# Attention kernel: five of eight reciprocal spreads by DMA through DRAM, and the next batch's projections one step earlier

## The diff under test

Of every eight steps' reciprocals only the first three (`SHUFFLED = 3`) are still spread by VectorE's shuffles. For the other five, SyncE's queue stores the whole tile of reciprocals to DRAM once per group and loads each step's two rows back, broadcast over 32 partitions for each head, straight into the slot of `rspread`. The last batch (`g >= STEPS * LAST`) keeps its shuffles. Also, the next batch's `xT` and `qk` projections, their copies and their stores go one step earlier in the programs of TensorE, ScalarE and VectorE (the stacking of q and k too), half of the normalisation of x (`prep_xn`) goes to the last step of the batch before, and the transfers that begin `rows_dram` go from the start to after the third group's loads. The diff, cut to its core:

```diff
+    SHUFFLED = 3
...
+        rinv_dram = nc.dram_tensor("rinv_dram", (2, P, HALF // 2), F32, kind="Internal").ap()
...
+        def shuffles_by(g):
+
+            if g >= STEPS * LAST:
+                return SHUFFLED * (LAST * STEPS // GROUP) + g - STEPS * LAST + 1
+            return SHUFFLED * (g // GROUP) + min(g % GROUP + 1, SHUFFLED)
+
+        def loaded(g):
+
+            return g < STEPS * LAST and g % GROUP >= SHUFFLED
...
         def _(sp):
...
+            def begin_rows():
+
+                sp.wait_ge(consts_ready, CONSTS)
...
+                for r in range(PAIRS + 1):
+                    sp.dma_start(rows_dram[CAP * r:CAP * r + P, :], zeros_and_ones[:, 0:ROW]).then_inc(rows_begun, 16)
+
+            for G in range(LAST * STEPS // GROUP):
+                sp.wait_ge(rinv_ready, G + 1)
+                sp.dma_start(rinv_dram[G % 2], rinv[:]).then_inc(rinv_stored, 16)
+                sp.wait_ge(rinv_stored, 16 * (G + 1))
+                for j in range(SHUFFLED, GROUP):
+                    g = STARTS[G] + j
+                    wait(sp, chunk_added, g - SPREADS + 1)
+                    sp.dma_start(rspread[:, g % SPREADS, :],
+                                 rinv_dram[G % 2].rearrange("(h j c) n -> h j (c n)", h=HEADS, c=2)[:, j:j + 1, :]
+                                 .to_broadcast([HEADS, DH, HALF])).then_inc(rspread_loaded[g % SPREADS], 16)
+                if G == 2:
+                    begin_rows()
...
         def _(pool):
-                pool.wait_ge(rspread_ready, g + 1)
+                if loaded(g):
+                    pool.wait_ge(rspread_loaded[g % SPREADS], 16 * (g // SPREADS + 1))
+                else:
+                    pool.wait_ge(rspread_ready, shuffles_by(g))
...
         def _(act):
-                        if s in (2, 3):
-                            xT_high(b + 1, s - 2)
-                        if s in (4, 5, 6, 7):
-                            qk_high(b + 1, s - 4)
+                        if s in (1, 2):
+                            xT_high(b + 1, s - 1)
+                        if s in (3, 4, 5, 6):
+                            qk_high(b + 1, s - 3)
...
-                        if s in (0, 1):
-                            prep_xn(b + 1, range(s * TH, s * TH + TH))
-                        if s in (9, 11):
-                            stack_parts(b + 1, 1 - par, (s - 9) // 2)
-                        if s in (7, 9):
-                            store_parts(b + 1, (s - 7) // 2)
+                        if s in (8, 10):
+                            stack_parts(b + 1, 1 - par, (s - 8) // 2)
+                        if s in (6, 8):
+                            store_parts(b + 1, (s - 6) // 2)
+                    if s == 0 and not last:
+                        prep_xn(b + 1, range(0 if first else TH, T))
+                    if s == STEPS - 1 and b + 2 < NB:
+                        prep_xn(b + 2, range(TH))
...
-                wait(dve, rspread_ready, STARTS[G])
+                wait(dve, rinv_stored, 16 * min(G, LAST * STEPS // GROUP))
+                wait(dve, rspread_ready, shuffles_by(STARTS[G] - 1) if G else 0)
...
-                        if s in (3, 4):
-                            xT_low(b + 1, s - 3)
-                        if s in (5, 6, 7, 8):
-                            qk_low(b + 1, s - 5)
+                        if s in (2, 3):
+                            xT_low(b + 1, s - 2)
+                        if s in (4, 5, 6, 7):
+                            qk_low(b + 1, s - 4)
...
                     for n in due(g, GROUP + 2, SPREAD_BY):
-                        if last and n in STARTS[:-1] and n >= STEPS * LAST:
-                            invert(STARTS.index(n))
-                        spread(n // STEPS, n % STEPS)
+                        if not loaded(n):
+                            if last and n in STARTS[:-1] and n >= STEPS * LAST:
+                                invert(STARTS.index(n))
+                            spread(n // STEPS, n % STEPS)
...
-                        if s == 2:
+                        if s == 1:
                             wait(pe, res_ready, m - 1)
                             xT(bb, 0)
-                        if s == 3:
+                        if s == 2:
                             pe.wait_ge(xT_lo_ready, 2 * bb + 1)
                             xT(bb, 1)
-                        if s in (4, 5, 6, 7):
-                            if s == 4:
+                        if s in (3, 4, 5, 6):
+                            if s == 3:
...
-                            qk_proj(bb, s - 4)
+                            qk_proj(bb, s - 3)
```

More of the change, by code:

```diff
@@ L274, in gnn_moe @@
         rspread_ready = sem("rspread_ready")
+        rinv_stored = sem("rinv_stored")
+        rspread_loaded = [sem(f"rspread_loaded{i}") for i in range(SPREADS)]
         scaled_ready = sem("scaled_ready")
@@ L418, in _ @@
             load_x(2)
[L420 to L424, removed]
+            def begin_rows():
+                sp.wait_ge(consts_ready, CONSTS)
+                zeros_and_ones = gather[:, :, :].rearrange("p j d -> p (j d)")
+                for r in range(PAIRS + 1):
[12 more added lines that the diff above has]
+                    begin_rows()
             sp.wait_ge(ctx_done, STEPS * NB)
@@ L668, in prep_xn @@
                 if tiles[0] == 0:
-                    act.wait_ge(shift_ready, min(bb, 2) + 1)
+                    act.wait_ge(shift_ready, 1 + [bb in of for of in BATCHES].index(True))
                     wait(act, res_ready, 2 * (bb - 2))
@@ L1361, in last_contexts @@
                 for s in range(first, STEPS):
-                    dve.wait_ge(rspread_ready, g + s + 1)
+                    dve.wait_ge(rspread_ready, shuffles_by(g + s))
                     dve.tensor_tensor(slots[s - first], slots[s - first], rspread[:, s % SPREADS, :], ALU.mult).then_inc(tail_step, 1)
@@ L1595, in body @@
                     if not last:
-                        if s == 2:
+                        if s == 1:
                             wait(pe, res_ready, m - 1)
                             xT(bb, 0)
-                        if s == 3:
+                        if s == 2:
                             pe.wait_ge(xT_lo_ready, 2 * bb + 1)
                             xT(bb, 1)
-                        if s in (4, 5, 6, 7):
-                            if s == 4:
+                        if s in (3, 4, 5, 6):
+                            if s == 3:
                                 pe.wait_ge(xT_lo_ready, 2 * bb + 2)
                             else:
-                                pe.wait_ge(qk_lo_ready, 4 * bb + s - 4)
-                            qk_proj(bb, s - 4)
+                                pe.wait_ge(qk_lo_ready, 4 * bb + s - 3)
+                            qk_proj(bb, s - 3)
                     if s == 8 and not first:
```

## The computation

```python
q, k, v = ...                       # (8, 4 heads, 1024, 32), from _layernorm(x)
scores = jnp.einsum('bhnd,bhjcd->bhnjc', q, kc) / jnp.sqrt(Dh)
scores = jnp.clip(scores, -10.0, 10.0)
scores = jnp.where(mask == 0, -10.0, scores)
attn = jax.nn.softmax(scores, axis=-1)      # per head and per chunk of 128 keys
ctx = jnp.einsum('bhnjc,bhjcd->bhnd', attn, vc)   # summed over the 8 chunks
out = ctx @ Wo.T + bo + x                   # then layer norm, and x + out
```

## The kernel as it stood

| | before |
|---|---|
| time, median of 3 runs | 833.13 us (832.84 to 834.87) |
| the profiled execution: its time, its span | 834.35 us, 832.5 us |
| busy, TensorE matmul (PE) | 677.9 us, 81% |
| busy, VectorE (DVE) | 726.4 us, 87% |
| busy, ScalarE (ACT) | 564.4 us, 68% |
| busy, GpSimd (POOL) | 557.1 us, 67% |
| chain that ended last | DVE 47%, PE 24%, issue 11%, POOL 11% |

### Its profile

The page is one execution under the profiler, slowest core; times in us unless marked ns, Lnnn a source line. Parts: engine busy times, 40 slices in busy tenths (PEclk is TensorE's granted clock), DMA queues, the critical chain, the costliest instruction groups (busy, mean ns, idle before and its releaser), DMA issues.

```text
span 832.5 us, 20549 instructions
## 1 busy us (share of the span) xinstructions
PE 677.9 (81%) x6427; PEld 384.6 (46%) x6427; DVE 726.4 (87%) x2033; ACT 564.4 (68%) x1091; POOL 557.1 (67%) x571
## 2 busy tenths in 40 slices
PE   4698699999999998999999787575630499999994
PEld 1333233333334333333333223564510499999994
DVE  4989999999999999999999999987662288888883
ACT  4686587997997987978978675634500377777772
POOL 1211566996896896987978999858777155555554
PEclk9789899999999999999999999555555599999998
DMA  8924503204104014032032002100111222222210
GB/s 278 240 61 116 133 2 102 52 1 134 21 26 128 2 39 114 3 85 69 1 103 52 1 2 61 42 28 29 40 53 53 54 67 74 78 79 74 67 48 1
DMA packets 47597, 54.36 MB, mean 65 GB/s; under 512 B 7669, under 2 KB 31314, under 8 KB 47491
## 3 DMA queue, kind: packets, MB, share of 16 engines
q10 hardware_dynamic: 12672, 23.07, 10.5%
q1 hardware_dynamic: 29858, 21.41, 9.6%
q0 software_dynamic: 4960, 8.58, 3.2%
HBM read 34.03 MB, written 20.75 MB: 66 GB/s over the span
## 4 chain that ended last, share of the span: by engine, by line
DVE 47%; PE 24%; issue 11%; POOL 11%; DMA 2%; ACT 2%; SPq 1%; POOLq 0%; ACTq 0%; DVEq 0%
DVE w L980 13%; DVE prob_ring L980 10%; DVE rspread L1001 9%; POOL rows_dram L597 5%; DVE prob_ring L990 3%; PE score_ps L1455 3%; PE score_ps L1456 3%; PE score_ps L1457 3%; PE sum_ps L1735 2%; PE sum_ps L1741 2%; PE sum_ps L1737 2%; PE sum_ps L1739 2%; DVE qk_lo L962 2%; POOL ctx_sb L537 2%; POOL ctx_acc L542 1%
## 5 line engine op out<-in xcount | busy, mean ns | idle before, releaser
L1497 PE MATMUL score_ps<-stack_mem 128*128 128x512 f16 x512 | 146.5, 391 | 41.4 <-DVE prob_ring L980 35.3
L537 POOL TENSOR_TENSOR ctx_sb<-ctx_sb,rspread 128x512 f32<-128x512 f32 x108 | 139.5, 1292 | 34.6 <-DVE rspread L1001 23.0
L751 ACT ACTIVATE prob_ring<-prob_ring 128x1024 f32<-128x1024 f32 x128 | 133.0, 1051 | 43.7 <-DVE prob_ring L980 43.7
L980 DVE SCALAR_TENSOR_TENSOR w<-score_ps,limit 128x1024 f32<-128x1024 f32 x128 | 150.0, 1215 | 4.8 <-PE score_ps L1497 4.7
L980 DVE SCALAR_TENSOR_TENSOR prob_ring<-score_ps,limit 128x1024 f32<-128x1024 f32 x128 | 149.8, 1213 | 1.1 <-PE score_ps L1497 0.9
L604 POOL DMA_INDIRECT out_x<-xn,limit x91 | 89.6, 985 | 86.4 <-DVE xn L1352 71.3
L751 ACT ACTIVATE w<-w 128x1024 f32<-128x1024 f32 x128 | 133.5, 1051 | 17.6 <-DVE w L980 16.8
L542 POOL TENSOR_TENSOR ctx_acc<-ctx_acc,ctx_sb 128x512 f32<-128x512 f32 x93 | 119.4, 1284 | 7.3
L874 ACT ACTIVATE xn<-score_ps,vec 128x128 f32<-128x128 f32 x364 | 99.1, 383 | 11.5 <-PE score_ps L1457 10.4
L1497 PEld LDWEIGHTS score_ps<-stack_mem 128*128 128x128 f16 x512 | 34.4, 98 | 151.3 <-DVE prob_ring L980 77.9
L1001 DVE STREAM_SHUFFLE rspread<-prob_ring 128x256 f32<-128x256 f32 x256 | 101.3, 449 | 0.0
(11 more groups left out here) (238 smaller groups left out, 1583.6 us busy)
## 6 DMA issues: line engine op xcount, KB each, us to landing
stack_mem<-qk_dram ACTq DMA_DIRECT2D x56, 256.0 KB, 4.3
ctx_sb<-rows_dram SPq DMA_DIRECT2D x91, 66.5 KB, 1.9
qk_dram<-qk_hi ACTq DMA_DIRECT2D x16, 256.0 KB, 3.1
qk_dram<-qk_lo ACTq DMA_DIRECT2D x16, 256.0 KB, 4.2
x<-in_adj SPq DMA_DIRECT2D x4, 512.0 KB, 7.5
ctx_sb<-in_adj SPq DMA_DIRECT2D x4, 512.0 KB, 10.0
stack_mem<-qk_dram SPq DMA_DIRECT2D x16, 128.0 KB, 3.7
w<-in_L_ffn_W SPq DMA_DIRECT2D x4, 512.0 KB
```

What stands on the lines that cost most here:

```text
L537: pool.tensor_tensor(fresh, fresh, by, ALU.mult).then_inc(scaled_ready, 1)
L751: act.activation(prob_at(s, u), prob_at(s, u), ACT.Exp, scale=1.0 / SCORE).then_inc(exp_done, 1)
L980: dve.scalar_tensor_tensor(out=prob_at(s, u), in0=score_ps[:, 2 * u:2 * u + 2, :], scalar=-LIMIT * SCORE, in1=limit[:, k:k + 1, half * HAL ...
L1497: ins = pe.matmul(score_ps[:, h, :], kstack[:, par, h, k * P:k * P + P], qstack[:, par, h, half * HALF:half * HALF + HALF], start=True, st ...
```

## Measured

Run time went down by 1.4%.

| | before | after |
|---|---|---|
| time, median of 4 runs | 834.0 us (832.84 to 835.36) | 822.65 us (819.6 to 823.01) |
| ratio after to before | | 0.9855, 95% interval 0.9833 to 0.9877 |
| the profiled execution: its time, its span | 834.35 us, 832.5 us | 819.6 us, 817.7 us |
| busy, TensorE matmul | 677.9 us, 81% | 669.0 us, 82% |
| busy, VectorE | 726.4 us, 87% | 689.7 us, 84% |

The kernel became 11.4 us faster by the medians. The granted clock of TensorE is 1.00 in the middle of the attention before and after, so it has no part in the difference there.

What follows compares the result with a forecast made beforehand. The prediction took VectorE to bound the attention, with TensorE next; two thirds of TensorE's waits won, 2.8 us a batch or 19 us over seven batches less the start and end, made 833 less 18, 815 us, range 804 to 828.

Steps and rivals of the forecast that it cites:

- The main cause: In the attention VectorE sets the pace, busy 19.96 of 20 us; the change takes ten of sixteen steps' shuffles off it.
- what VectorE gave up: Attention, first seven batches: 20 shuffles x 0.451 = 9.0 us a batch, 63 us in all; not all can come back.
- the forecast 2.8 us: Attention: time won per batch, from two thirds of TensorE's waits; 19 us over seven batches less the start and end.
- TensorE's listed waits for the clips: Before its score matmuls TensorE stood 20.6 us in 280, 4.3 us a batch; two thirds taken as won.
- The floor of 53.9 us a batch: Attention: TensorE's limit on a batch, about 53.9 us, so at most 30 us can be won over seven batches.
- the step of 2.83 us: Attention: TensorE's need for a step without projections, 2.83 us, read from 320.58 to 323.41.
- the start and the end: Stretches subtracted from the 19 us won over seven batches; the sum then takes 18 us off 833.
- the forecast 18 us: Whole kernel: 833 less 18 is 815 us, with the experts' part unchanged.
- some eight us of slack for the loads: GpSimd, from a group's first chunk to the fourth, the first needing a transfer: some eight us, nothing put on the path.
- the moved projections take nothing off: Attention: moving the projections was claimed to take nothing off VectorE.
- The feared way to be slower: Late loads starve GpSimd and stop context copies: 1.6 us in each of fourteen groups, 23 us, about 838; slower 0.05.

## Review

### Why the prediction was right, and where its terms were off

**The main cause, and it was forecast.** In the middle of the attention VectorE set the pace: it was busy 279.16 of 280 us. The change takes the shuffles of ten of a batch's sixteen steps off it, and a batch takes 55.55 us instead of 58.17. With all loads kept and equally long shuffles into unread memory put back on VectorE, a batch took 58.23 us and the kernel 838.92 us, against 822.65 for the change and 833.51 to 834.0 before. So the gain is VectorE's time. The prediction put it at 2.8 us a batch; it is 2.6.

**Most of what VectorE gave up didn't reach the time, as forecast, but it was less than forecast.** The prediction multiplied the 20 shuffles of a batch by their mean of 0.451 us and came to 9.0 us. The shuffles overlap each other, and what follows them, as VectorE's timeline before shows:

```profile
90.84 0.43 DVE L1001 STREAM_SHUFFLE rspread<-prob_ring 128x256 f32<-128x256 f32 x1
...
91.19 0.43 DVE L1001 STREAM_SHUFFLE rspread<-prob_ring 128x256 f32<-128x256 f32 x1
...
91.52 0.20 DVE L903 TENSOR_TENSOR mean<-stats 128x32 f32<-128x32 f32 x1
```

The two shuffles of a step take 0.68 us from the first one's start to the next operation, so ten steps gave back 6.8 us a batch, and 2.6 of them reached the time. TensorE was next. VectorE's clips (the clipping and masking of the scores) now wait 14.0 us of 280 for scores, and the chain that ended last goes through TensorE for 44% of the span instead of 24%.

That the forecast 2.8 us came so near is in part luck. The prediction took two thirds of TensorE's listed waits for the clips as won, but these only fell from 20.6 us in 280 (4.3 a batch) to 14.9 (3.0 a batch), a third. The rest shows as TensorE's busy time, 258.39 us in 280 before for 4.81 batches, 53.7 a batch, and 265.08 for 5.04 after, 52.6, for the same matmuls. Probably matmuls that run into a wait are partly listed as busy; no run shows it directly. Either way the listed wait was no exact bound of what can be won. The floor of 53.9 us a batch is 58.2 less 4.3; the step of 2.83 us that the prediction names beside it doesn't enter it.

**The term that was missing: nothing was charged to the first batch, where VectorE's small operations now run into GpSimd's, some 7 us more than before.** The prediction took about 18 us off the time; the medians show 11.4. It let the start and the end count only as stretches where less is won, and said of GpSimd only that its order doesn't change; its timing did. In batch 0 VectorE runs a chain of nineteen small operations for the layer norm of later batches. GpSimd, which used to pause for a shuffle that stood behind that chain, has its reciprocals by transfer and in time now and works right through it, and an operation of VectorE that begins under one of GpSimd's ends only with it: eight took 1.14 to 1.30 us instead of 0.2. The chain went from 5.8 to 11.7 us. With one wait that keeps GpSimd still during the chain, it took 3.7 us, batch 0 took 60.21 us instead of 69.29, and the kernel 813.09 us. That is 20 us under the kernel before, which lost about 2 to two such operations itself. So the forecast 18 us were there to be had; the collisions took 9.1 us of batch 0, 7.0 more than in the kernel before, and by the medians 9.6. The Trainium skill, "SBUF — State Buffer", section "Who interferes with whom", says that a VectorE instruction with two SBUF inputs contends with a GpSimd instruction that reads SBUF, and one in a two-port mode, such as `tensor_scalar` can enter, with GpSimd, and that whichever comes second is fully blocked for the whole of the other's instruction. By that rule both kinds in this chain should be hit, and the trace agrees: the eight long ones are `TENSOR_TENSOR`, `SCALAR_TENSOR_TENSOR` and `TENSOR_SCALAR`, all from SBUF alone. The clips, which read the scores from PSUM, took 1214 to 1216 ns on average before and after, with GpSimd as busy as ever.

**The transfers cost nothing on the path, but only because the projections were moved.** The prediction found some eight us of slack for the loads and put nothing on the path; with the change no score matmul waits for a transfer in the middle of the attention, and GpSimd never waits for a load. It also held that the moved projections take nothing off VectorE. That is true and missed their use. With the transfers alone, the next batch's q and k landed too late: TensorE's scores waited for them five times in the 280 us from 200 to 480, where five batches fit; the last of a batch's stacking transfers took 10.3 to 10.9 us from issue to landing, against 5.4 us at most before the change. The one looked at was issued 4.7 us after the first of the group's broadcast loads; in the changed kernel the same one is issued as the loads begin and lands after 5.5 us. A batch took 55.8 to 58.6 us, and the kernel 826.02 us. With the move alone it took 833.0 us, no change. The two parts belong together: the move is worth 1.7 us a batch with the loads and nothing without them.

**The feared way to be slower, late broadcast loads that starve GpSimd, didn't come in the changed kernel.** GpSimd's waits in the middle fell, those for VectorE's layer-norm statistics (`moments`) from 22.9 to 14.2 us in 280. With the transfers alone it did come in small: GpSimd waited for a load three times, 5.7 us together, beside the late stacking of q and k. One of these waits, 2.7 us in the first batch, kept GpSimd still for the second half of the chain of small operations, so only two of them were long and that batch took 62.51 us instead of 69.29. That is why leaving out the move cost 3.4 us and not 10.

**Not settled.** The last batch won 2.8 us although one of its steps grew from 3.14 to 6.16 us while the chain that ended last goes through GpSimd's chunks there (474 to 515 us, almost without a break, where before the change it went back to VectorE at 488); and of the 16.1 us that the attention ends earlier, 1.3 are lost again behind it (2.2 of 24.9 when GpSimd was held still during the statistics). In the two kernels where VectorE kept its full work (the move alone, and the unread shuffles) nothing was lost behind the attention, so the loss goes with the faster attention and not with the moved `rows_dram` transfers. No run took it apart further.

### What to carry to other kernels

When work is taken off a full engine, look at the engines that it used to hold back as well: what they now do at the same time can slow the first one, here GpSimd's back-to-back operations under a chain of VectorE's small SBUF operations. A wait that looks like a loss can be the cure, if the waiting engine has slack; it gave 9.6 us here. Price removed work from start to start and not by the mean length of an operation: 6.8 us a batch here and not 9.0. And when a batch gets shorter, its prefetches have to be issued earlier too, the more so where new transfers run beside them.

### What the runs showed of the hardware

VectorE's operations of 128x32 from SBUF took 0.17 to 0.21 us, but 1.14 to 1.30 us when they began in the midst of one of GpSimd's of 128x512, and they ended within 0.1 us of it. The shuffles (0.45 us) and the clips weren't touched. It seems to go the other way too. Where such operations of VectorE were running as one of GpSimd's 128x512 operations began, they stayed at 0.2 us and GpSimd's was longer: 1.38 us in the kernel before, 1.37 with the move alone and 1.58 with the transfers alone. Of the others that read `ctx_sb`, none that began before 500 us took over 1.33 us, in any of the six kernels.

Five broadcast loads of a group, 256 KB each, go slowly and steadily when nothing runs beside them. The DMA view of the kernel after, 255 to 270 us in 40 slices (busy tenths, then GB/s):

```profile
DMA  5789999999999522222222222222222222222222
GB/s 161 142 306 350 235 218 186 202 246 224 229 197 224 98 49 93 82 109 104 93 109 93 104 104 93 109 98 98 104 93 109 98 98 104 93 109 98 98 104 93
```

The stacking and the loads together fill the engines for the first third, up to 350 GB/s; then the loads alone keep about two tenths of the engines busy at some 100 GB/s, so by these two figures a group's 1.28 MB would need about 13 us alone, an estimate. That is about half of the 28 us that a group of eight steps lasts.
